# Finer chunks of TensorE work and a new instruction order in a three-part decoder layer

### What is the reference?

```python
def layer(x, ctx):                       # x, ctx: 512 x 512 for one core
    h = layernorm(x)                     # 1. self-attention, 16 heads of 32
    q, k, v = heads(h @ W_attn + b_attn)
    q, k = layernorm(q) * gq + bq, layernorm(k) * gk + bk
    p = softmax(causal(q @ k.T / sqrt(32)))
    x = x + (p @ v) @ W_proj + b_proj
    h = layernorm(x)                     # 2. cross-attention, 16 heads of 32
    s = heads(h @ Wq.T + bq) @ heads(ctx @ Wk.T + bk).T / sqrt(32)
    w = softmax(top_k(s, 32))            # the 32 largest of 512 scores in a row
    x = x + (w @ (ctx @ Wv.T + bv)[chosen]) @ Wo.T + bo
    h = quant8(layernorm(x))             # 3. MLP, 512 -> 2048 -> 512
    g = silu(h @ ternary(w_gate).T) * (h @ ternary(w_up).T)
    return x + quant8(g) @ ternary(w_down).T
```

### Which lines change?

The three banks are no longer taken in rotation: the last number of a unit's first chunk names the bank. The products `k`, `q`, `v`, `ck`, `cv`, `cq`, `out`, `xout`, `co` and `down` are split in chunks that stand in the list one by one. The instructions of tile 0 behind the first k and q, and those of the last tile, which were written by hand, are now units of the lists, and the lists of TensorE, ScalarE, VectorE and GpSimd have a new order. In the last tile the gate products and the hidden transposes go to `score_ps`, and the quantization of `x2n` starts from centred rows. Two loads change places, and so do the first row factor of ScalarE and the bias copies. The core of the diff:

```diff
@@ the order of TensorE @@
-cq.0 xT.1 ck.1 k.1 cs.1 q.1 v.1 cp.0.0 cv.0 kT.1 qT.1 cp.0.1 ck.2 ss.1.0 cv.1 sp.1.0.0 sp.1.0.1 xT.2 ck.3 sv.1.0 cs.2 k.2 ss.1.1
-q.2 sp.1.1.0 sp.1.1.1 v.2 sv.1.1 ss.1.2 cv.2 sp.1.2.0 sp.1.2.1 kT.2 qT.2 sv.1.2 ss.1.3 cv.3 sp.1.3.0 sp.1.3.1 co.0 sv.1.3 cp.1.0
-cp.1.1 out.1 cs.3 co.1 x1T.1 cp.2.0 cq.1 cp.2.1 xT.3 cs.4 co.2 k.3 cp.3.0 q.3 ss.2.0 v.3 sp.2.0.0 sp.2.0.1 wsum cp.3.1 cs.5 sv.2.0
-ss.2.1 co.3 sp.2.1.0 sp.2.1.1 cp.4.0 ss.2.2 sv.2.1 sp.2.2.0 sp.2.2.1 sv.2.2 cp.4.1 cs.6 xout.0 ss.2.3 co.4 kT.3 qT.3 sp.2.3.0
-sp.2.3.1 cp.5.0 sv.2.3 cp.5.1 cs.7 x2T.0 out.2 ss.3.0 co.5 x1T.2 cp.6.0 cp.6.1 sp.3.0.0 cq.2 sp.3.0.1 sv.3.0 cs.8 gate.0.0
-gate.0.1 gate.0.2 ss.3.1 gate.0.3 up.0.0 up.0.1 up.0.2 up.0.3 co.6 cp.7.0 sp.3.1.1 sp.3.1.0 cp.7.1 hT.0.0 hT.0.1 cs.9 sv.3.1
 ...
-gate.2.0 gate.2.1 gate.2.2 gate.2.3 co.12 cp.13.0 cp.13.1 hT.2.0 hT.2.1 hT.2.2 hT.2.3 cs.15 down.2 co.13 cp.14.0 cp.14.1 co.14
-cp.15.0
+v.0.0.0 v.0.1 v.0.2 qT.0.1 v.0.3 kT.0.2 ck.1.0.1 s0.0 ck.1.1 s0.1 ck.1.2 s0.2 ck.1.3 s0.3 xT.1.0 ck.0.0.2 ck.0.1 ck.0.2 p0.0 p0.1
+ck.0.3 sv.0.0.1 p0.2 sv.0.1.0 p0.3 sv.0.2.1 k.1.0.2 sv.0.3.0 k.1.1 out.0.0.0 out.0.1 out.0.2 out.0.3 out.0.4 k.1.2 k.1.3 q.1.0.1
+x1T0.0.2 q.1.1 x1T0.1.0 cq0.0 cq0.1 q.1.2 cs.0 q.1.3 cv.0.0.2 cv.0.1 cv.0.2 cv.0.3 cq.0.1.0 qT.1.1 cq.0.2 cq.0.3 kT.1.2 ck.2.0.1
+cs.1 ck.2.1 ck.2.2 ck.2.3 out.1.0.0 cv.1.0.1 cv.1.1 ss.1.0 cv.1.2 cv.1.3 v.1.0.2 v.1.1 v.1.2 cp.0.0 cp.0.1 v.1.3 sp.1.0.0 sp.1.0.1
+co.0.0.1 cs.2 sv.1.0 co.0.1 xT.2.2 ss.1.1 out.1.1 k.2.0.1 k.2.1 k.2.2 sp.1.1.0 sp.1.1.1 k.2.3 ss.1.2 sv.1.1 ck.3.0.2 ck.3.1 cp.1.0
+ck.3.2 out.1.2 sp.1.2.0 sp.1.2.1 ck.3.3 ss.1.3 sv.1.2 cv.2.0.1 cv.2.1 sp.1.3.0 sp.1.3.1 cv.2.2 cp.1.1 sv.1.3 out.1.3 cs.3 out.1.4
+cv.2.3 co.1.0.2 co.1.1 cp.2.0 q.2.0.0 q.2.1 q.2.2 q.2.3 x1T.1.2 co.2.0.1 cp.2.1 cq.1.0.2 cq.1.1 cq.1.2 cq.1.3 co.2.1 qT.2.0 cs.4
+kT.2.2 cv.3.0.1 cv.3.1 ss.2.0 cv.3.2 cv.3.3 v.2.0.0 v.2.1 v.2.2 wsum.2 v.2.3 cp.3.0 cp.3.1 co.3.0.1 sp.2.0.0 co.3.1 sp.2.0.1
+xT.3.2 xout.0.0.0 xout.0.1 xout.0.2 xout.0.3 cs.5 k.3.0.1 k.3.1 cp.4.0 k.3.2 k.3.3 q.3.0.2 ss.2.1 q.3.1 q.3.2 q.3.3 sv.2.0 v.3.0.1
+sp.2.1.0 cp.4.1 v.3.1 v.3.2 cs.6 v.3.3 xout.0.4 out.2.0.2 sp.2.1.1 co.4.0.1 ss.2.2 co.4.1 kT.3.1 qT.3.1 cp.5.0 cp.5.1 cs.7
+co.5.0.1 out.2.1 co.5.1 sv.2.1 sp.2.2.0 sp.2.2.1 ss.2.3 out.2.2 sv.2.2 out.2.3 cp.6.0 x2T.0.1 sp.2.3.0 sp.2.3.1 co.6.0.0 ss.3.0
+sv.2.3 out.2.4 x1T.2.2 sp.3.0.0 cp.6.1 cq.2.0.2 cq.2.1 cq.2.2 cq.2.3 sp.3.0.1 co.6.1 cs.8 sv.3.0 cp.7.0 ss.3.1 co.7.0.2 xout.1.0.0
+xout.1.1 xout.1.2 xout.1.3 up.0.0.1 sp.3.1.0 cp.7.1 cs.9 co.7.1 cp.8.0 xout.1.4 out.3.0.2 out.3.1 sp.3.1.1 co.8.0.1 gate.0.0.0
+ss.3.2 sv.3.1 out.3.2 sp.3.2.0 cp.8.1 cs.10 co.8.1 sp.3.2.1 gate.0.1.1 ss.3.3 sv.3.2 gate.0.2.0 gate.0.3.1 up.0.1.0 up.0.2.1
+cp.9.0 sp.3.3.0 out.3.3 sp.3.3.1 sv.3.3 cp.9.1 co.9.0.0 out.3.4 up.0.3.1 x2T.1.2 cs.11 co.9.1 up.1.0.2 cp.10.0 x1T.3.0 cq.3.0.0
 ...
+cp.13.1 cs.15 co.13.1 hT.2.0.0 hT.2.1.1 hT.2.2.2 hT.2.3.1 down.2.0.2 cp.14.0 down.2.1 down.2.2 co.14.0.1 down.2.3 xout.3.0.0
+xout.3.1 xout.3.2 cp.14.1 co.14.1 xout.3.3 cp.15.0 co.15.0.2 cp.15.1 co.15.1 xout.3.4 x2T.3.1 up.3.0.2 gate.3.0 gate.3.1 gate.3.2
+up.3.1.0 up.3.2.1 gate.3.3 up.3.3.2 hT.3.2 hT.3.0 hT.3.3 hT.3.1 down.3.0.0 down.3.1 down.3.2 down.3.3
@@ the order of VectorE @@
-hs.8.1 smax.14.1.0 smax.18.1.1 hs.20.2 smax.22.1.2 smax.24.1.3 smax.34.2.0 ws.36 hs.39.3 smax.39.2.1 smax.42.2.2 smax.49.2.3
-x2a.50.0 smax.56.3.0 smax.65.3.1 ha.68.0 smax.72.3.2 smax.81.3.3 x2a.81.1 ha.93.1 x2a.104.2 ha.112.2
+m0.0.0 m0.0.1 m0.0.2 m0.0.3 tu.0.0 su.0.1 tu.0.1 tu.0.2 su.0.3 tu.0.3 x1s.0 x1n.0 x1d.0 hs.1.1 smax.8.1.0 smax.13.1.1 smax.15.1.2
+smax.18.1.3 hs.26.2 smax.32.2.0 ws.33 smax.42.2.1 hs.46.3 smax.48.2.2 smax.54.2.3 x2a.55.0 smax.58.3.0 smax.66.3.1 x2a.73.1
+smax.73.3.2 smax.79.3.3 ha.89.0 ha.97.1 x2a.103.2 ha.115.2
 """
 GPSIMD = """
-max.0 nb.0 max.1 p.0.0 p.0.1 xn.2 nb.1 hn.1.1 hn.1.0 p.0.2 p.0.3 max.2 nb.2 p.1.0 p.1.1 max.3 nb.3 p.1.2 p.1.3 sv.1.0 max.4 nb.4
@@ loads @@
+            sp.dma_start(wa[:, :, columns("v")], wa_in[:, :, columns("v")].rearrange("c p n -> p c n")).then_inc(*wv_in.step(0, 16))
             sp.dma_start(xb[:, 1, :], rows(x_rows, 1)).then_inc(*x_in[1].step(0, 16))
-            sp.dma_start(wa[:, :, columns("v")], wa_in[:, :, columns("v")].rearrange("c p n -> p c n")).then_inc(*wv_in.step(0, 16))
@@ TensorE @@
-            order = [0, 1, 2]
-
-            def bank(u):
-
-                b = order.pop(0)
-                order.append(b)
+            def bank(u, b):
+
-            def projection(kind, t):
-                ps = bank((kind, t))
-                pe.wait_ge(*copied(("xT", t)))
-                bias(ps, 0, columns(kind).start)
-                projected(kind, t, range(NC), ps).then_inc(*x_full.step((kind, t)))
+            def projection(kind, t, c, b=None):
+                u = (kind, t)
+                if c == 0:
+                    bank(u, b)
+                    pe.wait_ge(*copied(("xT", t)))
+                    if (kind, t) == ("v", 0):
+                        pe.wait_ge(*wv_in[0])
+                    bias(shared(u), 0, columns(kind).start)
+                mm = product(shared(u), lambda c: xT[:, c, :], lambda c: wa[:, c, columns(kind)], (c,))
+                if c == NC - 1:
+                    mm.then_inc(*x_full.step(u))
+            def first_scores(turn_):
+
+                if turn_ == 0:
+                    pe.wait_ge(*copied(("kT", 0)))
+                    pe.wait_ge(*copied(("qT", 0)))
+                else:
+                    pe.wait_ge(*ss0_full[turn_ - 1])
+                for j in range(HG):
+                    head, g = slice(j * HD, (j + 1) * HD), (j + turn_) % NG
+                    mm = pe.matmul(score_ps[:, g, j * P:(j + 1) * P], qT[head, 0, g, :], kT[head, g, 0:P],
+                                   start=False, stop=turn_ == NG - 1)
+                mm.then_inc(*ss0_full.step(turn_))
+            def cross_values(n, h, b=None):
+
                 g = place(n)[0]
+                u = ("co", n)
+                if h == 0:
+                    bank(u, b)
+                    pe.wait_ge(*copied(("cv", g)))
+                if (n, h) == (SLOTS - 1, 1):
+                    pe.wait_ge(*tail_act["turned"])
+                    pe.wait_ge(*tail_dve["turned"])
+                else:
+                    pe.wait_ge(*s_free[h][("cp", n)])
                 for k in range(NT):
 ...
+            def cross_keys(g, c, b=None):
+                u = ("ck", g)
+                if c == 0:
+                    bank(u, b)
+                    pe.wait_ge(*ctx_in[0])
+                    pe.wait_ge(*wck_in[0])
+                mm = product(shared(u), lambda c: wck[:, c, g * P:(g + 1) * P], lambda c: ctxT[:, c, :], (c,), start=True)
+                if c == NC - 1:
+                    mm.then_inc(*x_full.step(u))
+            def cross_projected(t, c, b=None):
+
+                u = ("xout", t)
+                if c == 0:
+                    bias(bank(u, b), HD, D)
+                    pe.matmul(shared(u), ident[:], x1[:, t % 2, :], start=False, stop=False)
+                    return
+                if c == 1:
+                    pe.wait_ge(*wo_in_[0])
+                pe.wait_ge(*copied(("co", NG * t + c - 1)))
+                mm = pe.matmul(shared(u), cT[:, c - 1, :], woT[:, c - 1, :], start=False, stop=c == NC)
+                if c == NC:
+                    mm.then_inc(*x_full.step(u))
+            def gate_or_up(kind, t, n, b=None):
+
+                u, w = (kind, t, n), wgT if kind == "gate" else wuT
+                if t == 0:
+                    pe.wait_ge(*w_sign[2 * NF - 1])
+                ps = bank(u, b) if (kind, t) != ("gate", NT - 1) else score_ps[:, n, :]
+                pe.wait_ge(*copied(("x2T", t)))
+                product(ps, lambda c: x2T[:, c, :], lambda c: w[:, c, n * 512:(n + 1) * 512], start=True).then_inc(*x_full.step(u))
-                ps = bank(("v", 0))
-                pe.wait_ge(*wv_in[0])
-                bias(ps, 0, 2 * D)
-                projected("v", 0, (0,), ps)
-                unit("kT", 0)
-                projected("v", 0, (1,), ps)
-                unit("qT", 0)
-                projected("v", 0, (2,), ps)
-                pe.wait_ge(*copied(("kT", 0)))
-                pe.wait_ge(*copied(("qT", 0)))
-                for turn_ in range(NG):
-                    for j in range(HG):
-
-                        head, g = slice(j * HD, (j + 1) * HD), (j + turn_) % NG
-                        mm = pe.matmul(score_ps[:, g, j * P:(j + 1) * P], qT[head, 0, g, :], kT[head, g, 0:P],
-                                       start=False, stop=turn_ == NG - 1)
-                    mm.then_inc(*ss0_full.step(turn_))
-                    if turn_ < NG - 1:
-                        pe.wait_ge(*ss0_full[turn_])
-                projected("v", 0, (3,), ps).then_inc(*x_full.step(("v", 0)))
-                for g in range(NG):
-                    pe.wait_ge(*exp0[g])
```

(133 more changed lines are left out.)

410 lines of the change are left out of this document (199 added, 211 removed).

### What does the profiler show before the change?

How to read it: one execution, slowest core, us unless ns; L and a number is a source line. 1 busy time by engine, 2 the same in 40 slices (tenths; PEclk the granted TensorE clock), 3 DMA queues, 4 the chain that set the end, 5 groups by cost and what they waited for, 6 DMA issues and landing times.

```text
span 483.3 us, 7772 instructions; the slowest of 8 cores (473.4 to 483.3 us)
## 1 busy us (share of the span) xinstructions
PE 361.9 (75%) x2506; PEld 212.4 (44%) x2506; DVE 399.1 (83%) x891; ACT 327.6 (68%) x716; POOL 173.1 (36%) x226
## 2 busy tenths in 40 slices
PE   2978799799897785688777876967988386437476
PEld 0344456544766343545354445453554234224224
DVE  3661399949907999997999999999999999999353
ACT  1152299676659999988898989879785595443230
POOL 1511014221321227456444663432754355322000
PEclk9998799989999898859898978988999787855977
DMA  8992063000005764322225002000000000000000
GB/s 217 340 343 104 23 203 144 2 0 3 1 1 203 264 250 140 109 103 88 87 89 174 1 2 87 24 1 1 1 2 22 1 1 1 22 1 0 1 0 22
DMA packets 8055, 37.22 MB, mean 77 GB/s; under 512 B 1488, under 2 KB 1744, under 8 KB 4176
## 3 DMA queue, kind: packets, MB, share of 16 engines
q1 hardware_dynamic: 7296, 36.70, 21.9%
q10 hardware_dynamic: 720, 0.03, 0.1%
HBM read 35.67 MB, written 1.05 MB: 76 GB/s over the span
## 4 chain that ended last, share of the span: by engine, by line
DVE 36%; PE 28%; issue 17%; ACT 12%; POOL 5%; ACTq 1%; DMA 1%; DVEq 0%; POOLq 0%
DVE top L1002 14%; DVE cW L1007 14%; PE shared_ps L353 7%; ACT sP L756 3%; PE score_ps L345 3%; POOL cS L1240 3%; PE shared_ps L501 2%; PE score_ps L434 2%; PE shared_ps L345 2%; PE shared_ps L563 2%; DVE snb L1013 2%; ACT mlp L903 1%; ACT cS L723 1%; PE shared_ps L544 1%; DVE mcol L1073 1%
## 5 line engine op out<-in xcount | busy, mean ns | idle before, releaser
L1007 DVE MATCH_REPLACE8 cW<-top,cW 128x512 f32<-128x512 f32 x192 | 128.4, 677 | 0.0
L1002 DVE MAX8 top<-cW 128x8 f32<-128x512 f32 x192 | 122.7, 681 | 0.0
L1240 POOL TENSOR_TENSOR cS<-cS,cW 128x512 f32<-128x512 f32 x62 | 77.7, 1273 | 22.2 <-ACT cS L723 19.4
L345 PE MATMUL score_ps<-ident,cS 128*128 128x128 f32 x256 | 42.2, 314 | 33.7 <-POOL cS L1240 26.6
L1002 DVE MAX8 top<-cS 128x8 f32<-128x512 f32 x62 | 39.7, 682 | 22.3 <-ACT cS L732 22.3
L345 PEld LDWEIGHTS score_ps<-ident,cS 128*128 128x128 f32 x256 | 33.5, 161 | 42.8 <-issue 31.1
L1234 POOL TENSOR_TENSOR nbias<-nmax,clog 128x2 f32<-128x2 f32 x32 | 6.2, 195 | 122.0 <-ACT clog L714 121.9
L739 ACT ACTIVATE cPT<-score_ps 128x1024 f32<-128x1024 f32 x31 | 31.6, 1025 | 21.8 <-PE score_ps L345 21.8
L723 ACT ACTIVATE cS<-cS,nbias 128x512 f32<-128x512 f32 x64 | 42.5, 714 | 4.3 <-POOL nbias L1234 4.2
L1007 DVE MATCH_REPLACE8 cW<-top,cS 128x512 f32<-128x512 f32 x62 | 41.5, 677 | 0.0
L345 PE MATMUL score_ps<-ident,sP 128*128 128x128 f32 x160 | 25.2, 298 | 18.9 <-ACT sP L756 16.9
(11 more groups left out here) (187 smaller groups left out, 694.4 us busy)
## 6 DMA issues: line engine op xcount, KB each, us to landing
stage<-in_mlp SPq DMA_DIRECT2D x24, 1024.0 KB, 4.9
wa<-in_wa SPq DMA_DIRECT2D x8, 256.0 KB, 6.9
xb<-in_x SPq DMA_DIRECT2D x4, 256.0 KB, 3.2
wa<-in_wa SPq DMA_DIRECT2D x1, 1024.0 KB, 11.0
mlp<-in_ctx_t SPq DMA_DIRECT2D x1, 1024.0 KB, 13.0
mlp<-in_wck SPq DMA_DIRECT2D x1, 1024.0 KB, 15.3
wproj<-in_wproj SPq DMA_DIRECT2D x1, 1024.0 KB, 17.4
wcq<-in_wcq SPq DMA_DIRECT2D x1, 1024.0 KB, 20.4
```

Source lines behind the costliest of these rows:

```text
L345: mm = pe.transpose(ps[:, c * P:(c + 1) * P], source(c), ident[:])
L1002: dve.max(top8[:, p, j, r, :], source(j)).then_inc(*topk.step((n, r, "max", j)))
L1007: dve.match_replace(cW[:, j, :], top8[:, p, j, r, :], source(j), REPLACED).then_inc(*topk.step((n, r, "replace", j)))
L1240: pool.tensor_tensor(cS[:, n % 2, j, :], cS[:, n % 2, j, :], cW[:, j, :], ALU.mult).then_inc(*prob.step((n, j)))
```

### How long did it take before?

| what | before |
|---|---|
| time, median of 3 runs | 491.37 us (484.81 to 491.5) |
| the profiled execution's own time | 485.09 us |
| its span, slowest core (core 1) | 483.3 us |
| spans of the eight cores | 473.4 to 483.3 us |
| VectorE (DVE) busy | 399.1 us, 83% |
| TensorE (PE) busy | 361.9 us, 75% |
| ScalarE (ACT) busy | 327.6 us, 68% |
| GpSimd (POOL) busy | 173.1 us, 36% |
| DVE's share of the chain that ended last | 36% |
| first MAX8 of the top-32 search starts | 58.57 us |

### What was expected?

The prediction took VectorE's top-32 search to bound the kernel, each idle microsecond in it lengthening the run. From 488 us, -16 + 5 - 2 = -13 us gave 475 us, with a range of 465 to 487.

### What happened to the run time?

Run time went down by 5.9%.

| | before | after |
|---|---|---|
| median of 4 runs | 491.44 us (484.81 to 501.07) | 459.13 us (458.61 to 460.5) |
| ratio of the times | | 0.941, 95% interval 0.929 to 0.953 |
| profiled execution | 485.09 us | 458.94 us |
| its span, slowest core | 483.3 us | 457.1 us |
| first MAX8 of the top-32 search | 58.57 us | 54.03 us |

By these times the kernel is about 6% faster. In some executions the cores of one die run at a lower granted clock and take longer, and they are left out of the comparisons, so that an experiment whose median is far above its lowest time is compared by its lowest time, its span and its waits, and one kernel, which ran so every time, by the cores of the other die. Timed again beside the experiments, the kernel before took 479.46 to 485.68 us in the 15 executions that count, in the middle 483.3 us; against that the gain is 24 us, or 5%.

A forecast was written before the change was run, and what follows sets the result against it.

The forecast's parts named there:

- the sum: Whole kernel: -16 us of waits, +5 us of later search start and -2 us at the end, together -13 us.
- What bounds the kernel: VectorE's top-32 search, 58.6 to about 445 us: every idle microsecond of VectorE in it lengthens the kernel.
- The term of -16 us for the waits: VectorE's waits for score copies of blocks 2 and 3: some 16 of 22.3 us vanish.
- All of the 6.2 us and 10 of the 16.1 us: Two waits for late score copies: the 6.2 us one vanishes wholly, the 16.1 us one by about 10 us.
- The serial chain: Tile 1's self-attention stays serial on the score banks, so only about 10 of the 16.1 us wait vanish.
- The term of +5 us for a later search: Before the first scores: about 11 us of added products against 4.65 us of idle TensorE, search starts 5 us later.
- The term of -2 us for the end: Last tile: 3.86 us projection no longer delays the last transposes, saving some 1.5 us; score banks save about 0.5 us.
- The strongest way to the other side: Chunks between first score turns delay the start 11 us, new 10 us waits in tiles 2 and 3: 491 us.

### Why was the prediction wrong?

The direction and the place were right, the size was half: 475 us with 465 to 487 were predicted, 459.13 measured; the sum was -13 us, and the profiled spans differ by -26.2 us. The sum also started from 488 us, the middle of three executions of before, where 15 later ones have 483.3 us in the middle; with that as the start it would have given 470 us, still 11 us too high.

The main cause of the measured outcome: in the kernel before VectorE, which sets the pace, stood idle for 26.6 us inside its top-32 search, because TensorE came late with scores (22.3 us of it before the scores of blocks 2 and 3), and the new list lets TensorE deliver in time: 5.3 us of idle time are left. It takes two things at once. One is which work stands ahead of the scores: with about 24 us of products of tiles 1 and 2 put back to their old places, still in chunks, the waits are 26.3 us, the span is 19.7 us longer and the lowest time is 478.4 us. The other is that the pieces are small: with the same order but six kinds of product whole where they began, the waits are 17.0 us and the kernel takes 475.2 us, and with four kinds of sum whole where they ended they are 28.9 us and it takes 480.6 us, beside 483.3 us for the kernel before. These costs overlap and do not add to the 26.2 us; each of the three arrangements undone alone gives back 15 to 22 us of span. Busy time of TensorE is the same (361.9 and 362.1 us), so a shorter or faster TensorE is not the cause.

**What bounds the kernel: right.** The prediction said that each idle microsecond of VectorE in the search lengthens the kernel. Search minus waits is 360 us in the profiles before and after, and again in all six kernels with something undone (with the two groups put back 386.6 - 26.3 us, with everything whole 409.7 - 50.1 us).

**The term of -16 us for the waits: mis-sized.** All of the 6.2 us and 10 of the 16.1 us were to go, because the self-attention of tile 1 stays serial on the score banks. It measured -21.3 us: both waits went completely, and of the small ones (4.3 us before) others of 5.3 us are left. The serial chain was no bound: its parts now follow each other with chunks of products between them, and the scores of block 3 are made at 112.2 us, 8.6 us before VectorE asks for them.

**The term of +5 us for a later search: the step that failed, and with the wrong sign.** The search starts 4.5 us earlier on the slowest core, and 2.7 us earlier in the middle of the eight (56.99 to 54.30 us). The prediction took 11 us of products against 4.65 us of idle TensorE, charged the rest to the start, and let this stand for the whole start. The price of the products themselves was not far off: with those of tile 1 put back behind the first scores, the search starts at 50.79 us in the middle of the cores, 3.5 us earlier than after, and on the two cores of that run that were granted the full clock it starts at 49.03 and 49.41 us, 5.0 and 5.6 us earlier than the same cores after; between the slowest cores the difference is 1.26 us. What failed is that three gains at the start had no term.

First, one part of the diff was left without a price: the first row factor ahead of the six bias copies. With the start put back (the row factor, the first normalization and the wait for all bias rows) the search starts 3.54 us later on the slowest core, 2.65 us in the middle of the eight, and the span is 4.4 us longer; ScalarE's queue was held for 4.38 us by six issues.

Second, the finer filling of tile 0. Even with the products of tile 1 put back, the search starts 6.2 us earlier than in the kernel before (50.79 against 56.99 us in the middle of the cores), so about 3.5 us are left beside the row factor. In the kernel before, a key product of the context in one piece (5.24 us on the slowest core) stands between the third and the fourth transposition of the probabilities; in chunks, six of its eight passes run between the scores and the first transposition, where TensorE would wait for the first exponentials. That this is the whole of the 3.5 us was not tried.

Third, the granted clock. From 24 us to the first scores TensorE was idle for 7.55 of 34.57 us on the slowest core before, at a granted clock of 0.84, so in part at 1.2 GHz; the key product took 5.24 us there, and a product of the same size at 62.97 us of the same profile took 3.60 us. After, it is busy for 29.82 of 30.03 us, and all eight cores were granted 1.00 from 24 to 54 us, where they had 0.88 to 0.94 before. The Trainium skill ("TensorE: Matmul & The Clock Gate", What's actually happening) says that the array's clock is gated to 1.2 GHz when it has been idle and is 2.4 GHz when busy; the traces agree in the main, but not core by core: core 3 before was granted 1.00 from 24 to 50 us with 6.7 us idle, and it started the search at 55.27 us, where core 1, at 0.87, started it at 58.57 us.

**The term of -2 us for the end: mis-sized.** It measured -0.6 us. The last transposes follow the last MATCH_REPLACE8 by 1.27 us (420.73 - 419.46) instead of 3.24 us (448.34 - 445.10), the 1.5 us and more that were forecast. But TensorE, which no longer has a projection to do just then, runs at half its clock, and its short units on the critical chain take longer. The windows of after around those transposes, and the three units:

```profile
411.30:419.50 8.20, 3.66 (x24) 2.61 (x24) 8.16 (x19) 2.41 (x7) 1.46 (x3) 0.57 0.01 2
419.50:428.00 8.50, 5.94 (x26) 3.57 (x26) 2.00 (x3) 1.94 (x4) 0.00 (x0) 0.50 0.00 0
```

```profile
420.73 1.94 PE L355 MATMUL score_ps<-ident,cS 128*128 128x128 f32 x8 [4.03 <-DVE cS L1215]
423.55 1.92 PE L495 MATMUL shared_ps<-cPT,cv 128*32 128x128 f32 x16 [0.88 <-DVE cPT L1218]
...
425.93 2.08 PE L548 MATMUL shared_ps<-woT,cT 128*128 128x512 f32 x2 [0.46 <-ACT cT L783]
```

At a granted clock of 0.50 the eight transposes took 1.94 us, where the same eight took 1.04 us before, at 448.34 us, in a window of 445 to 453 us with a granted clock of 0.88; the sixteen value products took 1.92 us for 1.07, the last projection 2.08 us for 1.13. So from the end of the search to the statistics of the last rows it is 8.58 us where it was 7.84. All eight cores show it: 7.2 to 7.8 us before, with the transposes at 1.04 us, and 8.4 to 8.6 us after, with the transposes at 1.94 us. That the missing projection is why the clock stays low was not tried by itself. The last part, from the quantized hidden values to the end, then gained: 10.7 us (446.37 to 457.1) for 12.4 (470.93 to 483.3). That this is due to the score banks for the hidden transposes was not tried, and there is another reason in the profile: the granted clock there was 0.83 where it was 0.73, and the sixteen `down` products took 3.71 us where they took 4.70.

**The strongest way to the other side** (chunks between the first score turns delay the start by 11 us, new waits of 10 us in tiles 2 and 3) did not come: the four turns with three chunks between them reach from 25.51 to 30.48 us against 27.59 to 29.86 us before, and VectorE waits 4.75 us in all behind 142 us.

What stays open: the named banks stayed in every run, but for the three or four units that were given another one when products were put back, so what they bring by themselves is not known; nor is what the new lists of tiles 2 and 3 bring alone, nor how much of the two whole arrangements is the length of a piece and how much its place.

### What carries over to other kernels?

An engine that works through a fixed list is late not by its total load but by what stands ahead of the unit that another engine waits for: find in the trace the unit that ends the wait, and move everything that is not needed for it behind it or into earlier waits. Cut products into pieces that fit the waits they are to fill, and sum early what becomes ready early; with four kinds of sum whole almost the whole gain was gone (480.6 us beside 483.3), and with everything whole the kernel was slower than before. Look at all cores before an effect is sized: without the added products the search started 1.26 us earlier by the slowest cores, and 5.0 and 5.6 us earlier on two others. And look at the instruction queue of every engine on the first chain of the kernel: six copies issued ahead of one tiny activation, with what hung on them, cost 3.5 us of start on the slowest core and 2.65 us in the middle of the eight.

### What did the runs show of the hardware that was not expected?

- Work added into the waits of TensorE can steady its clock. With 11 us of products more ahead of the first scores, all eight cores were granted 1.00 from 24 to 54 us; without them, six of the eight were granted 0.92 to 0.95 from 24 to 50 us. Core for core the start of the search moved by 1.2 to 5.7 us, and by 5.0 and 5.6 us on the two cores that had the full clock anyway, so the same work cost little on one core and its full price on another.
- The reverse holds at the end: taking 3.86 us of projection out of TensorE's way brought the last transposes 2 us nearer, and the transposes, values and projection behind them ran at 0.50 instead of 0.88 and took 5.94 us for 3.24 us; the transposes took 1.94 us for 1.04 on all eight cores.
- A small copy issued from ScalarE held its stream for 0.67 to 0.73 us (2.01 us for three, 4.38 us for six), whatever little it moved (2 or 3 KB each).
